# Two-layer AdaLN FFN block: the shared LoRA pair folded into the dense kernel, and the gated LoRA on full 128-row matmuls

**Trace summary.** How to read it: one execution, slowest core, us unless ns; L and a number is a source line. 1 busy time by engine, 2 the same in 40 slices (tenths; PEclk the granted TensorE clock), 3 DMA queues, 4 the chain that set the end, 5 groups by cost and what they waited for, 6 DMA issues and landing times. The chain is left out here.

```text
span 456.2 us, 6746 instructions
## 1 busy us (share of the span) xinstructions
PE 447.9 (98%) x2006; PEld 362.6 (79%) x2006; DVE 406.4 (89%) x623; ACT 308.0 (68%) x539; POOL 342.0 (75%) x277
## 2 busy tenths in 40 slices
PE   7999999999999999999999999999999999999997
PEld 5877878878888888886788888888888777787875
DVE  3799999989999899999999899999999979787641
ACT  5567687666666776775676666797887889696310
POOL 3539999869999987998998889998998998231100
PEclk8899999999999999999999999999999999999999
DMA  8574643441000002000000140001000001111112
GB/s 300 193 238 138 223 142 102 176 181 50 1 1 0 1 2 92 2 0 2 0 0 2 34 164 0 1 1 61 33 1 2 0 1 43 50 48 46 46 63 77
DMA packets 11316, 28.73 MB, mean 63 GB/s; under 512 B 1264, under 2 KB 1648, under 8 KB 10000
## 3 DMA queue, kind: packets, MB, share of 16 engines
q1 hardware_dynamic: 11136, 28.04, 17.5%
q10 hardware_dynamic: 144, 0.26, 0.2%
HBM read 24.10 MB, written 4.19 MB: 62 GB/s over the span
## 5 line engine op out<-in xcount | busy, mean ns | idle before, releaser
L468 PE MATMUL psum<-mixed,wgu 128*128 128x512 f32 x896 | 247.5, 394 | 0.3 <-DVE wd L1048 0.2
L978 DVE SCALAR_TENSOR_TENSOR acc<-psum,kc,acc 128x512 f32<-128x512 f32 x336 | 233.8, 742 | 2.1 <-ACT acc L649 1.2
L468 PEld LDWEIGHTS psum<-mixed,wgu 128*128 128x128 f32 x896 | 166.4, 188 | 40.0 <-DVE resid L989 2.3
L887 POOL TENSOR_TENSOR resid<-resid,part 128x512 f32<-128x512 f32 x112 | 145.7, 1300 | 2.3 <-ACT part L661 1.9
L480 PE MATMUL psum<-hid,wd 128*128 128x512 f32 x448 | 137.1, 391 | 0.0
L649 ACT ACTIVATE acc<-psum,kc 128x512 f32<-128x512 f32 x112 | 76.4, 683 | 60.4 <-PE psum L468 45.0
L869 POOL TENSOR_TENSOR acc<-acc 128x512 f32<-128x512 f32 x56 | 74.7, 1334 | 40.2 <-ACT acc L641 38.6
L480 PEld LDWEIGHTS psum<-hid,wd 128*128 128x128 f32 x448 | 83.9, 188 | 19.0 <-DVE acc L978 1.0
L989 DVE SCALAR_TENSOR_TENSOR resid<-psum,kc,resid 128x512 f32<-128x512 f32 x112 | 82.7, 741 | 0.0
L661 ACT ACTIVATE part<-psum,kc 128x512 f32<-128x512 f32 x112 | 75.9, 679 | 0.1
L875 POOL TENSOR_TENSOR hid<-acc,hid 128x512 fp32r<-128x512 f32 x56 | 73.1, 1306 | 1.5 <-ACT hid L654 1.5
(11 more groups left out here) (114 smaller groups left out, 378.5 us busy)
## 6 DMA issues: line engine op xcount, KB each, us to landing
load<-codes SPq DMA_DIRECT2D x22, 256.0 KB, 3.3
resid<-codes SPq DMA_DIRECT2D x20, 256.0 KB, 3.1
load<-x_rows SPq DMA_DIRECT2D x4, 1024.0 KB, 6.1
resid<-x_phase SPq DMA_DIRECT2D x4, 1024.0 KB, 6.0
out<-acc SPq DMA_DIRECT2D x16, 256.0 KB, 2.0
load<-lora_a SPq DMA_DIRECT2D x1, 1024.0 KB, 4.8
load<-lora_b SPq DMA_DIRECT2D x1, 1024.0 KB, 5.1
kx<-k_raw SPq DMA_DIRECT2D x3, 256.0 KB, 5.8
```

The source lines that it names most:

```text
L468: last = pe.matmul(t, wgu_v[:, it, kind, g, :], mixed_v[:, tb % 2, half, g, :], start=(half == 0), stop=(half == 1))
L887: pool.tensor_tensor(r, r, part[:, n % 3, :].rearrange("p (b o) -> p b o", b=BB), ALU.add).then_inc(added, 1)
L978: dve.scalar_tensor_tensor(a, bank(name, u, g), sgu[:, u % IT, kind, g:g + 1], a, ALU.mult, ALU.add).then_inc(freed["dve"], 1)
```

**Timings so far.**

| | before |
|---|---|
| time, median of 3 runs | 457.72 us (457.36 to 458.32) |
| profiled execution: time, span | 458.0 us, 456.2 us |
| TensorE matmul busy | 447.9 us (98%), 2006 instructions |
| VectorE busy | 406.4 us (89%), 623 |
| ScalarE busy | 308.0 us (68%), 539 |
| GpSimd busy | 342.0 us (75%), 277 |
| load of codes, issue to landing | 3.3 us (256 KB) |
| mean granted TensorE clock | 0.992 of full speed |

**Task.**

```python
def reference(x, cond_128, fside_S_0, ...):              # x: (64, 32, 512) f32
    # first layer: conditional mix, then a gated FFN with 4-bit codes (I = 1792)
    x = x + L0_ffn(L0_cond(x, cond_128, ...), gate_w, gate_z, gate_s, up_w, ..., down_w, ...)
    # second layer: grouped 9-tap convolution plus context, then a dense layer with LoRA
    x = x + L1_ffn(L1_cond(x, cond_128, weight, c_weight, fside_S_0), ...)
    return x

def L1_ffn(x, gate, kernel, bias, lora_A, lora_B, lora_A_shared, lora_B_shared):
    base_out = jnp.matmul(x, kernel) + bias              # kernel: (512, 512)
    x_flat = x.reshape(8, -1, 512)
    A_eff = jnp.einsum('bn,nri->bri', gate, lora_A)      # rank 32, 16 pairs, 8 gate rows
    B_eff = jnp.einsum('bn,nor->bor', gate, lora_B)
    Ax = jnp.einsum('bri,bti->btr', A_eff, x_flat)
    delta = jnp.einsum('bor,btr->bto', B_eff, Ax)
    Ax_s = jnp.einsum('ri,bti->btr', lora_A_shared, x_flat)
    delta = delta + jnp.einsum('or,btr->bto', lora_B_shared, Ax_s)
    return base_out + delta.reshape(base_out.shape)
```

**Change tried.** The shared LoRA pair no longer has rows in the ax tile. Its product, a 512 x 512 matrix of rank 32, is made on the chip in four "fold" tiles at units 19, 21, 23 and 25 (one matmul each, 96 rows that hold the split parts stacked) and added to the raw dense kernel before that is split. Its factors are loaded after the codes of unit 2 and split at unit 1, and the dense kernel's load moves ahead of the convolution weights' load. The 64 gated LoRA columns then leave room for their own low parts: A is stacked as 64 high and 64 low columns, so an ax tile takes 7 matmuls, and its upper half, A's low part times x, is added back when ax is split. B is stacked as 64 high and 64 low rows, and the high part of ax is kept twice, so a lin tile takes 2 LoRA matmuls.

```diff
 
 CONVW_AT = 2 * IT
 LORA_A_AT, LORA_B_AT = UNITS - 11, (UNITS - 6, UNITS - 4, UNITS - 3, UNITS - 2)
-SHARED_A_AT = UNITS - 8
+SHARED_AT = 1
+FOLD_AT = (19, 21, 23, 25)
 KERNEL_AT = (UNITS - 6, UNITS - 4, UNITS - 4, UNITS - 3)
 KERNEL_LO_AT = (UNITS - 6, UNITS - 4, UNITS - 3, UNITS - 2)
-SHARED_AT = (UNITS - 2, UNITS + 2, UNITS + 6, UNITS + 10)
 FIRST_TURN = UNITS - 12
 AX_AT = UNITS
...
     if 0 <= v - LORA_A_AT < PH:
         out.append((("lora_a", v - LORA_A_AT), "dve2"))
+    if v in FOLD_AT:
+        out.append((("fold", FOLD_AT.index(v)), "fold"))
...
-        ar = wgu[:, 3072:6144].rearrange("p (k h t r) -> p h k t r", h=2, k=PH, t=TB)
+        sh_f = (kx[0:96, 0:H], kx[0:96, H:2 * H])
+        sh_r = (convw[0:96, 0, 0:H], convw[0:96, 1, 0:H])
+        sums = kx[0:64, 0:TOK]
+
+
+        ar = wgu[:, 3072:5120].rearrange("p (k t r) -> p k t r", k=PH, t=TB)
 
         def conv_in_slot(q):
             at = (0, 3 * TOK, 20 * TOK)[slot(q)]
             return wgu[:, at:at + 3 * TOK].rearrange("p (x e) -> p x e", x=3)
 
         kr = wgu[:, 6144:10240].rearrange("p (k h c m) -> p h k c m", h=2, k=PH, c=C)
-        br = wd[0:96, 0:4096].rearrange("p (t h c m) -> p h t c m", h=2, t=TB, c=C)
+        br = wd[:, 0:2048].rearrange("p (t c m) -> p t c m", t=TB, c=C)
         turned = (load[:, 4096:4608], load[:, 4608:5120])
         couts = load[:, 0:512]
...
                 load_codes(it)
+                if it == 2:
+                    sp.dma_start(kx[0:96, 0:2 * H], shared).then_inc(shared_in, 16)
...
                     is_freed(sp, "zero", IT - 1, 1)
+                    sp.wait_ge(sh_lo, 2)
+                    for k in range(PH):
+                        sp.dma_start(k_f(k), k_raw[:, 512 * k:512 * (k + 1)]).then_inc(k_rest_in[k], 16)
                     sp.dma_start(conv_f, conv).then_inc(conv_in, 16)
...
             sp.wait_ge(filled, place[("mix", TB - 1, G - 1)] + 1)
             sp.dma_start(la_f, lora_a).then_inc(la_in, 16)
             sp.wait_ge(agg_ready, TB)
-            sp.dma_start(sha_f.rearrange("p k r -> p (k r)"), shared[:, H:]).then_inc(shared_in, 16)
-            for k in range(PH):
-                sp.dma_start(k_f(k), k_raw[:, 512 * k:512 * (k + 1)]).then_inc(k_rest_in[k], 16)
-            sp.dma_start(shb_f, shared[64:96, 0:H]).then_inc(shared_b_in, 16)
...
 
+            def fold(k):
+
+                t = claim("fold", k)
+                if k == 0:
+                    pe.wait_ge(sh_lo, 2)
+                pe.matmul(t, sh_r[0][:, k * P:(k + 1) * P], sh_r[1], start=True, stop=True).then_inc(filled, 1)
+
             def gate_b(quarter):
...
                 pe.wait_ge(back_lo, 4 * tb + 4)
                 if tb == 0:
                     is_freed(pe, "lora_a", PH - 1)
-                    pe.wait_ge(sh_lo, 1)
-                n = 0
                 for k in range(PH):
-                    for w, x in THREE:
-                        last = pe.matmul(t[0:96, :], ar[:, w, k, tb, :], lin_in[:, tb % 2, x, k, :, :].rearrange("p b o -> p (b o)"),
-                                         start=(n == 0), stop=(n == 11))
-                        n += 1
+                    for x in ((0, 1), (0, 1), (0, 1), (1, 0))[k]:
+                        rows = 64 if x else P
+                        last = pe.matmul(t[0:rows, :], ar[:, k, tb, 0:rows],
+                                         lin_in[:, tb % 2, x, k, :, :].rearrange("p b o -> p (b o)"),
+                                         start=(k == 0 and x == 0), stop=(k == PH - 1 and x == 0))
                 last.then_inc(filled, 1)
 
...
                         n += 1
                 if c == 0:
+                    is_freed(pe, "lora_b", tb // 2 * 2 + 1)
+                    pe.wait_ge(ax_hi, 3 * tb + 3)
+                pe.matmul(t, br[:, tb, c, :], axr(tb)[:, 0, :], start=False, stop=False)
+                if c == 0:
                     is_freed(pe, "ax", tb)
-                    is_freed(pe, "lora_b", tb // 2 * 2 + 1)
-                    pe.wait_ge(sh_b_lo, tb + 1)
-                for n, (w, x) in enumerate(THREE):
-                    last = pe.matmul(t, br[:, w, tb, c, :], axr(tb)[:, x, :], start=False, stop=(n == 2))
-                last.then_inc(filled, 1)
+                pe.matmul(t, br[:, tb, c, :], axr(tb)[:, 1, :], start=False, stop=True).then_inc(filled, 1)
 
             idle_bank = bank("zero", 0, 2)
...
                 half, cols = divmod(quarter, 2)
                 for h in range(2):
-                    last = act.activation(br[0:64, 0, 2 * half + h, 2 * cols:2 * cols + 2, :].rearrange("p c m -> p (c m)"),
+                    last = act.activation(br[0:64, 2 * half + h, 2 * cols:2 * cols + 2, :].rearrange("p c m -> p (c m)"),
                                           bank("lora_b", quarter)[64 * h:64 * h + 64, 0:H // 2], ACT.Copy)
                 last.then_inc(lb_hi, 1)
...
-                act.wait_ge(ax_pads, 2 * min(tb + 1, 2))
+                act.wait_ge(ax_pads, min(tb + 1, 2))
+                act.activation(axr(tb)[64:96, 0, 0:256], t[0:32, 0:256], ACT.Copy).then_inc(ax_hi, 1)
+                act.activation(axr(tb)[96:128, 0, 256:512], t[32:64, 256:512], ACT.Copy).then_inc(ax_hi, 1)
                 act.activation(axr(tb)[0:32, 0, 0:256], t[0:32, 0:256], ACT.Copy)
-                act.activation(axr(tb)[32:64, 0, 256:512], t[32:64, 256:512], ACT.Copy)
-                act.activation(axr(tb)[64:96, 0, :], t[64:96, :], ACT.Copy).then_inc(ax_hi, 1)
+                act.activation(axr(tb)[32:64, 0, 256:512], t[32:64, 256:512], ACT.Copy).then_inc(ax_hi, 1)
 
             def kernel_hi(k):
-                act.wait_ge(k_rest_in[k], 16)
+                is_freed(act, "fold", k)
                 is_filled(act, "up", UNITS - 8 + k, G - 1)
                 act.activation(kr[:, 0, k].rearrange("p c m -> p (c m)"), k_f(k), ACT.Copy).then_inc(k_hi, 1)
...
                         back_in_hi(q)
                 for q in at(v, lambda q: turn_step(q) + 1):
                     turned_hi(q)
-                if v == SHARED_A_AT:
+                if v == SHARED_AT:
                     act.wait_ge(shared_in, 16)
-                    is_filled(act, "up", UNITS - 9, G - 1)
-                    act.activation(ar[:, 0, :, :, 64:96], sha_f.unsqueeze(2).to_broadcast([P, PH, TB, R]),
-                                   ACT.Copy).then_inc(sh_hi, 1)
-                if v in SHARED_AT:
-                    if v == SHARED_AT[0]:
-                        act.wait_ge(shared_b_in, 16)
-                        is_filled(act, "down", UNITS - 7, C - 1)
-                    act.activation(br[64:96, 0, SHARED_AT.index(v), :, :].rearrange("p c m -> p (c m)"), shb_f, ACT.Copy)\
-                       .then_inc(sh_b_hi, 1)
+                    for n in range(2):
+                        act.activation(sh_r[n], sh_f[n], ACT.Copy).then_inc(sh_hi, 1)
 
 
...
                     act.wait_ge(conv_in, 16)
+                    is_filled(act, "fold", PH - 1)
                     r = slice(256 * (u - CONVW_AT), 256 * (u - CONVW_AT + 1))
...
-                pool.memset(axr(tb)[0:32, :, 256:512].bitcast(F32), 0.0).then_inc(ax_pads, 1)
-                pool.wait_ge(ax_pads, 2 * tb + 1)
-                pool.memset(axr(tb)[32:64, :, 0:256].bitcast(F32), 0.0).then_inc(ax_pads, 1)
-                pool.wait_ge(ax_pads, 2 * tb + 2)
-
-            def shared_a_lo():
-                pool.wait_ge(sh_hi, 1)
-                pool.tensor_tensor(ar[:, 1, :, :, 64:96], sha_f.unsqueeze(2).to_broadcast([P, PH, TB, R]),
-                                   ar[:, 0, :, :, 64:96], ALU.subtract).then_inc(sh_lo, 1)
+                pool.memset(axr(tb).bitcast(F32), 0.0).then_inc(ax_pads, 1)
+                pool.wait_ge(ax_pads, tb + 1)
+
+            def shared_lo(n):
+
+                r = slice(32 * n + 32, 32 * n + 64)
+                pool.wait_ge(hid_lo, SHARED_AT)
+                pool.wait_ge(sh_hi, n + 1)
+                pool.tensor_tensor(sh_r[n][r, :], sh_f[n][r, :], sh_r[n][r, :], ALU.subtract).then_inc(sh_lo, 1)
+                pool.wait_ge(sh_lo, n + 1)
 
             for u in range(STEPS):
...
                 dve.wait_ge(la_hi, k + 1)
-                dve.tensor_tensor(ar[:, 1, k, :, 0:64],
+                dve.tensor_tensor(ar[:, k, :, 64:128],
                                   bank("lora_a", k)[:, 0:GB * R].rearrange("p (t r) -> p t r", t=TB),
-                                  ar[:, 0, k, :, 0:64], ALU.subtract).then_inc(freed["dve2"], 1)
+                                  ar[:, k, :, 0:64], ALU.subtract).then_inc(freed["dve2"], 1)
+
+            def add_fold(k):
+                dve.wait_ge(k_rest_in[k], 16)
+                is_filled(dve, "fold", k)
+                dve.tensor_tensor(k_f(k), bank("fold", k), k_f(k), ALU.add).then_inc(freed["fold"], 1)
 
             def lora_b_lo(quarter):
                 dve.wait_ge(lb_hi, quarter + 1)
                 half, cols = divmod(quarter, 2)
                 for h in range(2):
                     tb = 2 * half + h
```

(62 more changed lines are left out.)

**Forecast.** VectorE was taken to bound the first layer's units and TensorE the second layer's end. 457.7 - 8.2 (matmuls) + 0.4 (wait at the last ax tile) + 2.8 (fold additions) = 452.7 us, with 8 chances in 10 for 450.8 to 454.9.

**After the run.** New time over old: 0.9912, so faster.

The changed kernel takes 453.67 us (452.99 to 454.31, 4 runs) where the kernel before took 457.96 us beside it: a ratio of 0.9912, with a 95% interval of 0.9895 to 0.9929. That is 4.3 us less; 452.7 us was forecast, within 450.8 to 454.9. The profiled executions have spans of 456.2 and 451.9 us, at the same mean granted clock, 0.992.

What follows compares the result with a forecast made beforehand.

Steps and rivals of the forecast that it cites:

- matmuls leave TensorE's chain: Second layer, at the end, where TensorE runs without a gap: 36 fewer matmuls at 0.23 us each save 8.2 us.
- The count: Second layer: 5 of 12 matmuls from each of 4 ax tiles, 1 of 15 from 16 linear tiles, together 36.
- the last ax tile waits longer for VectorE's conversion: Last ax tile: one matmul less only lengthens its wait for VectorE's conversion, so 0.4 us of the saving is given back.
- the dropped shared halves bring nothing: VectorE's removed shared halves lie where TensorE leads, and so bring nothing more.
- The early split of the shared factors: Units 1 and 2: the earlier load and split should hide on ScalarE and GpSimd, at no cost.
- its strongest way to the other side: Unit 1: shared load (3.3 us) and GpSimd's two operations (1.3 each) cost about 5.5 us, giving 458.2; no separate chance.
- The fold was priced at 2.8 us: Units 20 to 26: four VectorE additions of 0.69 us, without idle time there, are paid in full, 2.8 us.
- its matmuls free in TensorE's slack: First layer: the four fold matmuls go into TensorE's slack, about 5.5 us of work in a unit's 5.9, at no cost.
- 7.8 was forecast: Second layer's net gain: 8.2 us for 36 fewer matmuls, less 0.4 us given back at the last ax tile.

**Why the prediction was right, and which of its steps missed.**

The main cause of the 4.3 us is TensorE's number of matmuls in the second layer. The change takes 16 out of the ax tiles and 16 out of the linear tiles, and TensorE runs through that layer almost without a gap. With all 32 put back as repeats the kernel took 459.25 us, slower than the kernel before (458.2 beside it), and the stretch from the first ax tile to the last addition went from 77.07 us to 82.43. The unchanged kernel needs 84.04 us for it. So 5.4 of the 7.0 us that the second layer gives are the matmuls; the first layer takes 3.0 us back.

That the time falls because matmuls leave TensorE's chain was right. The count was not: the prediction had an ax tile at 7 matmuls instead of 12 and so 36 fewer at the end. It is 8, so 32 fewer, 7.3 us at 0.227 us each and not 8.2. The slip is in reading the diff: each of the four k takes two matmuls.

That rows filled to 128 cost nothing more than 96 was taken for granted, and the trace bears it out: three LoRA matmuls of 96 rows took 0.69 us before, two of 128 rows 0.46 us after. The Trainium skill has the rule for the weights, in "TensorE: Matmul & The Clock Gate", section "LDWEIGHTS (loading the stationary operand)": the load's time goes by the columns and not by the rows. The trace agrees: 188 ns for the fold's 96 x 128 as for 128 x 128.

That the last ax tile waits longer for VectorE's conversion was right: the block ahead of it gained 1.65 us where 8 matmuls are 1.82. It was 0.2 us and not 0.4. That the dropped shared halves bring nothing was right for VectorE (four such subtractions put back in the changed kernel moved no stretch by more than 0.02 us) and missed 0.25 us on ScalarE, whose copies, put back, made block 0 of the second layer 24.71 us instead of 24.46.

Two things in the second layer were not in the prediction. In its first block TensorE's own work is 22.9 us, but the stretch takes 24.46: there, with the first layer's last down tiles still to be scaled, ScalarE and GpSimd set the pace, and with the 8 matmuls of that block put back it took only 0.24 us more. So 1.6 us of the saving is lost there. On the other side the second layer kept 1.6 us of gain when all 32 matmuls were back, 0.85 us in the first block and 0.66 in the last. In the kernel before TensorE lost 0.85 and 0.57 us in these two blocks by waiting for the low part of ax, and with the matmuls back it did not wait there. The new conversion makes the high part's second copy first, so that VectorE starts sooner (2.43 us from the first copy to the last low part instead of 2.93), and a linear tile's first LoRA matmul needs the high part alone. That this order is what removed the waits is read from the traces and was not tried alone. The dropped copies and subtractions are an unlikely cause, as they cost 0.25 us at most when they were put back, but they were not put back together with the matmuls.

The early split of the shared factors was said to hide. It costs 1.02 us by unit 5: GpSimd's two subtractions, 2.66 us, stand in front of the product of unit 1, which starts at 32.42 us instead of 31.67, and the next units wait for it. With the split moved to unit 6 the delay at unit 5 was gone, and 1.38 us came at units 6 to 8 instead, where GpSimd has no gap for it either; that kernel took 454.51 us. The price is GpSimd's time, not the load's. The prediction named this as its strongest way to the other side, at about 5.5 us (its terms, 3.3 us of load and twice 1.3 us, are 5.9): GpSimd's part came, the load's did not.

The fold was priced at 2.8 us: four additions of 0.69 us on a VectorE without idle time, which was said to set the pace of the first layer, and its matmuls free in TensorE's slack. It cost 1.87 us, and the mechanism was the wrong way round. The row read for it has TensorE busy for 20.00 of 20 us as well as VectorE. In the plain units ahead of the fold a unit takes 5.44 us, which is TensorE's 24 matmuls at 0.227 us. VectorE's eight operations last 0.74 us each but start 0.66 us apart, so they need 5.3 us: TensorE set the pace, and a VectorE busy for 20 of 20 us still had a little room. The Trainium skill says in "Perfetto Trace Analysis", section "Optimizing Scalar/DVE Operations", that a part of a profiled operation overlaps with the next one; the trace agrees with 742 ns of duration at a spacing of 0.66 us. In units 18 to 28 TensorE does more than the 24 matmuls of a unit and has 0.7 us of gaps in 59.3, while VectorE is busy for 55.9 of them. So there the matmuls are what is paid and the additions are not. 1.0 us is lost by unit 28, 0.25 at each of the four folds, and it stays at 1.0 when the additions are cut to 8 columns. With the fold's matmuls cut to 8 columns as well 0.8 us stay: three folds then add 0.14 us each, and at the second TensorE waits longer for ScalarE, 0.37 us.

The other 0.9 us come at units 28 and 29, far behind the additions, and by a collision that was not in the prediction. VectorE starts its subtraction of the convolution weights 1.04 us behind the silu of unit 28 and not 0.70 as before, when GpSimd has begun its product, and takes 1.24 us instead of 0.41. With the additions cut to 8 columns that operation took 0.41 us in both units, and the kernel 452.83 us (458.2 beside it). Even the kernel before has only the first of the two short, so that kernel's 1.6 us less than the changed one are 0.9 us of loss avoided and 0.7 us of better luck.

The total was within 1 us of the forecast because the misses offset each other, and that is luck. The second layer gave 6.97 us where 7.8 was forecast: the miscount took 0.9 us off, and the 1.6 us lost in its first block were nearly made up by the 1.5 us of waits that went away. The split cost 1.0 us that was left out, and the fold 0.9 us less than its price, which had been put on VectorE's time alone.

**What to carry to other kernels.**

Where matmuls of 96 rows leave a quarter of the array unused, stacking high and low parts on full rows saves whole matmuls, and the saving is their spacing (0.227 us here), in every stretch that TensorE sets. Count them tile by tile from the loops, and look in each stretch for the engine that comes next: in the first block ScalarE and GpSimd took back most of the saving. Work moved to an early "idle" place should be priced at the engine that does it, GpSimd above all. Where a row has two engines busy for 20.00 of 20 us, count each one's operations at the spacing at which they start and not at their length: the one that comes nearer to the stretch sets the pace, and extra work on it is paid in full, be it one matmul of 0.23 us.

**What the runs showed of the hardware.**

A subtraction of VectorE from SBUF to SBUF (128x256) took 0.41 us or 1.13 to 1.44 us in the same kernel, by where it fell beside GpSimd's product. Started 0.04 us ahead of the product or with it, it was short, and the product took 1.52 or 1.57 us instead of 1.30. Started 0.34 us or more behind the product, it was long and ended 0.28 us after the product's end. In between both were seen: 0.41 us at 0.12 us behind (the product took 1.69), 1.44 us at 0.13 us behind. The Trainium skill names a shared port for the two engines in "Perfetto Trace Analysis", section "Optimizing Scalar/DVE Operations"; the durations fit that, and no run here took GpSimd's operation away. In the changed kernel 0.34 us of delay on VectorE so turned into 0.8 us.

The start of the first unit's silu lay between 1.17 us earlier and 0.46 us later than in the kernel before, in the changed kernel and its seven variants, whose code up to there is the same. It goes together with TensorE's clock in these executions, though no run shows how much of it is due to that. In the kernel before and the four profiles that lay between 0.27 us earlier and 0.46 us later, the granted clock between 8 and 16 us was 0.57 or 0.58, a mix of both levels (1.2 and 2.4 GHz); of the four that lay 0.33 to 1.17 us earlier, three had 1.00 there and one 0.79. Stretches counted from a later event repeated within 0.02 to 0.05 us, so differences of a few tenths can be read from one profile if they are counted that way.

A matmul of 8 columns instead of 512 is not free: its weights still take 188 ns to load, and the four matmuls behind it took 1.18 us instead of 1.09. On a TensorE without a gap it set the work behind it back by 0.14 us, where one of 512 columns took 0.25.
